# Ternary weights cut later into quarters, residual transfers and two normalisations moved, in an eight-core RWKV-style layer

## What was changed

Of the 32 ternary halves, 16 (before: 24) are made in the r, k, v stage, the next 8 in the ck stage, and the last 8 as 16 quarters of 512 columns in the cv stage, with loads and stores of their own between the loads of x1. Block 0 of X is loaded by ScalarE's queue after the last r eviction, blocks 1 and 2 after (o, 11) of the block before (was: 8). The stores of x1 leave at the end of a block, no longer every four slices. xp has four buffers (was: five). In the tail of the cv stage the gate buffers go by slice. Block 1 is normalised (z3 of n = 7) in the last stage, as block 2 was and is; the statistics of n = 7 to 10, the squares and the normalisations of that stage come later, two of the last block's four pieces behind the last fold. The f8 results have eight buffers of their own (f8t), were four shared ones.

```diff
-FF1 = 24
+FF1 = 16
+FF2 = 24
...
+    def cr_gate(s, b):
+        return b if s < SL - TAIL else s - SL + TAIL
...
-        for b in range(3):
-            e.wait_ge(s_mm, U[("o", 8, b - 1) if b else ("r", 15, 2)] + 1)
+        for b in (1, 2):
+            e.wait_ge(s_mm, U[("o", 11, b - 1)] + 1)
             for g in range(4):
                 e.dma_start(out=X[:, b, 4 * g + 1:4 * g + 5, :],
                             in_=xB[b, :, 4 * g:4 * g + 4, :]).then_inc(s_xo[b][g], 16)
-        for t in range(FF1, 32):
+        for t in range(FF1, FF2):
             tern_store(t)
-            if t + 2 < 32:
+            if t + 2 < FF2:
                 tern_load(t + 2)
+
+        def quarter_load(q):
+            if q >= 2:
+                e.wait_ge(s_tq, q - 1)
+            t = FF2 + q // 2
+            k0 = 8 * (t % 2) + 4 * (q % 2)
+            e.dma_start(out=ffq[:, q % 2, :].rearrange("p (a q) -> p a q", q=128),
+                        in_=wtf[t // 2, :, k0:k0 + 4, :]).then_inc(s_fq[q % 2], 16)
+
+        def quarter_store(q):
+            e.wait_ge(s_tq, q + 1)
+            t = FF2 + q // 2
+            k0 = 8 * (t % 2) + 4 * (q % 2)
+            e.dma_start(out=wts[t // 4, :, t // 2 % 2, k0:k0 + 4, :],
+                        in_=w_q[:, q % 2, :].rearrange("p (a q) -> p a q", q=128)
+                        ).then_inc(s_wtq[q % 2], 16)
+
+        for j in range(2):
+            e.wait_ge(s_wts[j], 16 * (FF2 // 2))
         for i in range(48):
             x1_load(e, i)
+            if i in (0, 1):
+                quarter_load(i)
+            q = (i - 6) // 2
+            if i % 2 == 0 and 0 <= q < 16:
+                quarter_store(q)
+                if q + 2 < 16:
+                    quarter_load(q + 2)
...
-            if key == ("cr", SL - TAIL + 1, 2):
+            if key == ("cv", SL - 1, 2):
                 ln_stats(7)
-            if key == ("f8", 3, 0):
+            if key == ("f8", 4, 0):
                 ln_stats(8)
-            if key == ("f8", 3, 1):
+            if key == ("f8", 9, 1):
                 ln_stats(9)
-            if key == ("f8", 3, 2):
+            if key == ("f8", 9, 2):
...
-            if w == "cr" and s >= 1:
+            if w == "cr" and 1 <= s < SL - TAIL:
                 e.wait_ge(s_ed, EV[("cv", s - 1, b)])
+            elif w == "cr" and s:
+                e.wait_ge(s_ed, EV[("cv", s, b - 1) if b else ("cv", SL - TAIL - 1, s - SL + TAIL)])
...
-                if i >= 4:
-                    e.wait_ge(s_x5, i - 3)
-                e.activation(aT[:, i % 4, lo:W], bank(key)[:, lo:W], AF.Identity,
+                if i >= 8:
+                    e.wait_ge(s_x5, i - 7)
+                e.activation(f8t[:, i % 8, lo:W], bank(key)[:, lo:W], AF.Identity,
...
+                if (w, s) == ("r", SL - 1):
+                    for g in range(4):
+                        e.dma_start(out=X[:, 0, 4 * g + 1:4 * g + 5, :],
+                                    in_=xB[0, :, 4 * g:4 * g + 4, :]).then_inc(s_xo[0][g], 16)
         for b in range(3):
             for s in range(SL):
                 if s % 2:
                     p = s // 2
                     square(3 + b, p, X[:, b, 2 * p + 1:2 * p + 3, 1 + lo_of("o", b):343], ("o", s, b))
-                if s % 4 == 3:
-                    g = s // 4
+                for g in range(4 if s == SL - 1 else 0):
...
-                if s % 2 == 0:
-                    square3(b, s - 1)
-                if b >= 1 and s == SL - TAIL + 1:
-                    math(5 + b)
-                if b == 2:
-                    for k in range(4 * (s - SL + TAIL), 4 * (s - SL + TAIL + 1)):
-                        x3(0, k)
-            square3(b, SL - 1)
-        for k in range(4 * TAIL, 16):
+                if b == 0 and s % 2 == 0:
+                    square3(0, s - 1)
+                if b == 1 and s == SL - 2:
+                    math(6)
+                    square3(1, s - 1)
+            if b == 0:
+                square3(0, SL - 1)
+        for k in range(8):
             x3(0, k)
+        square3(1, SL - 1)
+        for k in range(8, 16):
+            x3(0, k)
+        square3(2, SL - 3)
+        square3(2, SL - 1)
 
         def square5(b, s):
             lo = lo_of("f8", b)
             square(9 + b, s // 2, x4(b, s - 1, 2)[:, :, 1 + lo:343], ("f8", s, b))
 
-        for b in range(3):
-            for s in range(SL):
-                evict("f8", s, b)
-                if s % 2:
-                    square5(b, s)
-                if s == 4:
-                    math(8 + b)
-                if b == 0:
-                    for k in (2 * s % 16, 2 * s % 16 + 1):
-                        x3(1 if s < 8 else 2, k)
+        math_mean(7)
+        for i in range(48 + 4):
+            if i < 48:
+                evict("f8", i % 16, i // 16)
+            if i >= 4 and (i - 4) % 2:
+                square5((i - 4) // 16, (i - 4) % 16)
+            if i == 1:
+                math_rstd(7)
+            if i in (6, 26, 42):
+                math_mean({6: 8, 26: 9, 42: 10}[i])
+            if i in (8, 27, 43):
+                math_rstd({8: 8, 27: 9, 43: 10}[i])
+            if 4 <= i < 12:
+                x3(1, 2 * i - 8)
+                x3(1, 2 * i - 7)
+            if 18 <= i < 26:
+                x3(2, 2 * i - 36)
+                x3(2, 2 * i - 35)
...
+        def tern_quarter(q):
+            e.wait_ge(s_fq[q % 2], 16 * (q // 2 + 1))
+            if q >= 2:
+                e.wait_ge(s_wtq[q % 2], 16 * (q // 2))
+            if q >= 1:
+                e.wait_ge(s_tq, q)
+            e.tensor_scalar(fsq[:, :], ffq[:, q % 2, :], -1.0, theta[:, 0:1],
+                            ALU.mult, ALU.is_gt, saturate=False).then_inc(s_scq, 1)
+            e.wait_ge(s_scq, q + 1)
+            e.scalar_tensor_tensor(w_q[:, q % 2, :], ffq[:, q % 2, :], theta[:, 0:1], fsq[:, :],
+                                   ALU.is_gt, ALU.subtract, saturate=False).then_inc(s_tq, 1)
...
-                    for _ in range(2 if b == 0 and s < 12 else 1):
+                    if t < FF1:
...
+                q = (3 * s + b - 1) // 2
+                if (3 * s + b) % 2 and q < 16:
+                    tern_quarter(q)
...
+                if b == 1 and s == SL - TAIL:
+                    math_var(6)
+                if b == 1 and s == SL - TAIL + 1:
+                    math_shift(6)
                 if s % 2 == 0:
                     fold4(6, "cv", b, s // 2 - 1)
-                if b >= 1 and s == SL - TAIL:
-                    math(5 + b)
-                    z3(5 + b, b - 1, 0)
-                if b >= 1 and s == SL - TAIL + 1:
-                    z3(5 + b, b - 1, 1)
-                    z3(5 + b, b - 1, 2)
-                if b >= 1 and s == SL - 1:
-                    z3(5 + b, b - 1, 3)
+                if b == 1 and s >= SL - TAIL + 1:
+                    z3(6, 0, 2 * (s - SL + TAIL) - 2)
+                    z3(6, 0, 2 * (s - SL + TAIL) - 1)
             fold4(6, "cv", b, 7)
             fold_end(6 + b)
+        math_var(7)
         for b in range(3):
-            n = 8 + b
             for s in range(SL):
                 add_f8(s, b)
                 if s % 2 and s >= 3:
                     fold4(9, "f8", b, s // 2 - 1)
-                if s == 4:
-                    math(n)
-                if s in (5, 7, 9, 11):
-                    z3(n, (b + 2) % 3, s // 2 - 2)
+                if b == 0:
+                    if s == 0:
+                        math_shift(7)
+                    if s in (1, 3, 5, 7):
+                        z3(7, 1, s // 2)
+                    if s == 5:
+                        math_var(8)
+                    if s == 6:
+                        math_shift(8)
+                    if s in (9, 11, 13, 15):
+                        z3(8, 2, s // 2 - 4)
+                else:
+                    if b == 2 and s in (1, 3):
+                        z3(9, 0, 2 + s // 2)
+                    if s == 10:
+                        math_var(8 + b)
+                    if s == 12:
+                        math_shift(8 + b)
+                    if s in (13, 15):
+                        z3(8 + b, b - 1, s // 2 - 6)
             fold4(9, "f8", b, 7)
             fold_end(9 + b)
+        z3(10, 1, 2)
+        z3(10, 1, 3)
```

More of the change, by code:

```diff
@@ L167, in build_program @@
     xa = at("xa", [128, 4, 2, XP], F32, XIN)
-    xp = at("xp", [128, 5, XP], F32, XIN)
+    xp = at("xp", [128, 4, XP], F32, XIN)
+    f8t = at("f8t", [128, 8, XP], F32, XIN)
+    ffq = at("ffq", [128, 2, 512], F32, XIN + 5504)
+    fsq = at("fsq", [128, 512], FP8, XIN + 9600)
+    w_q = at("w_q", [128, 2, 512], FP8, XIN + 10112)
     ffst = at("ffst", [128, 2, 1024], F32, XIN)
@@ L211, in build_program @@
     s_xa = [sem(f"s_xa{i}") for i in range(4)]
-    s_xp = [sem(f"s_xp{i}") for i in range(5)]
+    s_xp = [sem(f"s_xp{i}") for i in range(4)]
+    s_fq = [sem("s_fq0"), sem("s_fq1")]
+    s_wtq = [sem("s_wtq0"), sem("s_wtq1")]
+    s_tq, s_scq = sem("s_tq"), sem("s_scq")
```

(70 more changed lines are left out.)

## The program it belongs to

```python
# x: (4, 2048, 2048) float32; all weights 2048 x 2048; h, h2 are layernorms, _shift moves by one token
xr, xk, xv = (mu * h + (1 - mu) * _shift(h) for mu in (mu_r, mu_k, mu_v))
r = sigmoid(xr @ Wr.T);  k = xk @ Wk.T;  v = xv @ Wv.T
ek = exp(u + k);  wkv = ek * v / (ek + 1e-8)
x1 = x + (r * wkv) @ Wout.T
h2 = layernorm(x1)
xr2, xk2 = (mu * h2 + (1 - mu) * _shift(h2) for mu in (cmu_r, cmu_k))
x2 = x1 + sigmoid(xr2 @ cWr.T) * (square(relu(xk2 @ cWk.T)) @ cWv.T)
x3 = layernorm(x + x2)
scale = mean(abs(Wf));  w_t = clip(round(Wf / (scale + 1e-10)), -1, 1)
out = layernorm(x3 + x3 @ (w_t * scale).T + bias)
```

## Baseline

| | before |
|---|---|
| time, median of 3 runs | 1134.39 us |
| profiled execution, its own time | 1132.81 us |
| span of its slowest core | 1131.3 us (cores from 1126.4) |
| TensorE matmul busy | 993.3 us, 88% |
| VectorE busy | 612.3 us, 54% |
| ScalarE busy | 426.0 us, 38% |
| VectorE for one ternary half, two passes | 0.76 us and 1.30 us |
| moved by DMA | 161.18 MB, mean 142 GB/s |
| mean granted TensorE clock, that core | 0.937 |

### Profiler output for the unedited kernel

One profiled execution on the slowest core, in us unless ns is written; L12 is line 12 of the kernel. 1 busy time (PEld: TensorE's weight loads), 2 busy tenths in 40 slices (PEclk: granted clock), 3 DMA queues, 4 the chain that ended last, 5 costly groups with the idle time before them and its releaser, 6 DMA issues.

```text
span 1131.3 us, 19210 instructions; the slowest of 8 cores (1126.4 to 1131.3 us)
## 1 busy us (share of the span) xinstructions
PE 993.3 (88%) x6374; PEld 651.5 (58%) x6374; DVE 612.3 (54%) x935; ACT 426.0 (38%) x783; POOL 104.0 (9%) x209
## 2 busy tenths in 40 slices
PE   7488829999999999929999998999999996699990
PEld 4254506666666666616656565666666664366660
DVE  0779791111115535316688879222444457767987
ACT  3569772335311111101235587611111122466341
POOL 2450001000000000200013000000000000000000
PEclk9789859999999999969999999999999998699995
DMA  9862119999957998898379723696858641200213
GB/s 222 199 163 63 51 38 180 210 235 265 219 85 168 190 212 155 154 209 274 120 166 208 130 72 70 149 210 141 188 114 192 114 96 59 75 1 1 101 76 125
DMA packets 52080, 161.18 MB, mean 142 GB/s; under 512 B 5776, under 2 KB 16144, under 8 KB 51984
## 3 DMA queue, kind: packets, MB, share of 16 engines
q0 software_dynamic: 17280, 62.92, 32.6%
q1 hardware_dynamic: 31248, 80.13, 24.1%
q10 hardware_dynamic: 3456, 16.91, 4.4%
HBM read 197.56 MB, written 21.10 MB: 193 GB/s over the span
## 4 chain that ended last, share of the span: by engine, by line
PE 61%; DVE 13%; issue 9%; DMA 8%; ACT 7%; DVEq 1%; ACTq 0%; SPq 0%; POOL 0%; POOLq 0%
PE ps L549 57%; DVE M L837 3%; DMA ffst<-wt_ffn 3%; DMA X<-xB 2%; ACT aT L678 2%; ACT aT L613 2%; DMA xa<-xB 2%; PE ps L492 2%; PE ps L487 1%; DVE X L812 1%; DVE Xh L933 1%; DVE x4b L812 1%; DMA wts<-w_t 1%; ACT Xh L685 1%; DVE S L877 1%
## 5 line engine op out<-in xcount | busy, mean ns | idle before, releaser
L549 PE MATMUL ps<-M,wsl 128*128 128x342 bf16 (+1 forms) x2304 | 339.7, 309 | 23.5 <-DVE M L837 22.5
L549 PEld LDWEIGHTS ps<-M,wsl 128*128 128x128 bf16 x2304 | 225.8, 98 | 137.2 <-issue 28.7
L549 PE MATMUL ps<-mb,wsl 128*128 128x342 bf16 (+2 forms) x1536 | 229.9, 312 | 28.3 <-DVE X L897 22.0
L549 PE MATMUL ps<-Xh,wsl 128*128 128x342 bf16 (+1 forms) x1536 | 223.6, 308 | 0.0
L549 PEld LDWEIGHTS ps<-mb,wsl 128*128 128x128 bf16 x1536 | 150.7, 98 | 107.8 <-issue 30.8
L549 PEld LDWEIGHTS ps<-Xh,wsl 128*128 128x128 bf16 x1536 | 149.7, 97 | 74.2 <-issue 0.8
L635 ACT ACTIVATE r_t<-ps 128x342 f32<-128x342 f32 (+2 forms) x96 | 43.5, 453 | 262.7 <-PE ps L549 258.4
L848 DVE TENSOR_TENSOR tmp<-ps,s_t 128x342 f32<-128x342 f32 (+1 forms) x48 | 24.6, 512 | 190.9 <-PE ps L549 166.3
L549 PE MATMUL ps<-Xh,w 128*128 128x342 bf16 (+1 forms) x768 | 115.6, 312 | 9.5 <-ACT Xh L685 9.5
L549 PEld LDWEIGHTS ps<-Xh,w 128*128 128x128 fp8e4 x768 | 75.8, 99 | 49.1 <-issue 12.3
L613 ACT ACTIVATE aT<-xa,vec,c1mug 128x342 f32<-128x342 f32 (+1 forms) x144 | 84.9, 661 | 31.8 <-DVE M L837 19.7
(11 more groups left out here) (92 smaller groups left out, 763.8 us busy)
## 6 DMA issues: line engine op xcount, KB each, us to landing
ffst<-wt_ffn SPq DMA_DIRECT2D x64, 512.0 KB, 10.1
sx<-xB SPq DMA_DIRECT2D x24, 344.0 KB, 8.0
xa<-xB SPq DMA_DIRECT2D x24, 344.0 KB, 3.4
X<-xB SPq DMA_DIRECT2D x12, 688.0 KB, 12.9
x1s<-X ACTq DMA_DIRECT2D x12, 688.0 KB, 10.2
xp<-x1s SPq DMA_DIRECT2D x48, 172.0 KB, 4.1
wsl<-wt_r POOLq DMA_DIRECT2D x16, 512.0 KB, 10.2
wsl<-wt_k POOLq DMA_DIRECT2D x16, 512.0 KB, 10.3
```

The lines of the kernel that those rows point to most:

```text
L549: mm = e.matmul(bank(key)[:, lo:W], lhs[:, k, :], rhs, start=(k == 0), stop=(k == CH - 1))
```

## Timing with the edit

Change in run time: -2.2%.

The changed kernel takes 1109.36 us, the median of 4 runs, against 1134.97 us (4 runs). The ratio is 0.9775, with a 95% interval of 0.9756 to 0.9795: it is faster, by 25.6 us between the medians. Executions in which the cores of one die ran at a lower clock, such as one of these four at 1261.87 us, are in the medians but left out of every ratio here; the other three have a median of 1108.77 us. The profiled execution took 1109.95 us; its slowest core, core 3, has a span of 1108.4 us, and the spans of the cores now run from 1098.3 to 1108.4 us (before: 1126.4 to 1131.3). The mean granted clock of core 3 is 0.950.

The account below looks back on a forecast made before the run. TensorE was taken to bound the kernel over most of its span; 1134.4 us minus 19 at the output stage's start and minus 15 at the value stage's end gave about 1100 us, range 1089 to 1117.

Parts of the forecast that it names:

- both terms: Start of the output stage, where TensorE stands still: minus 19 us; end of the value stage, waiting for VectorE: minus 15 us.
- the gap is a wait for X: Output stage start: X, loaded about 25 us sooner with eight halves gone, lands before banks fill; minus 19 of 22.0 us.
- I give back 3 us to the weights: Output stage start: DMA was full and output weights must now arrive in pace; 3 us of the gain given back.
- 20 us back, 5 us given up, minus 15: End of the value stage: 20 of 22.5 us lost come back, VectorE's fuller last stage costs 5 us; minus 15 us.
- The sixteen ternary quarters cost nothing: In the 200 us cv stage: some 17 us more VectorE work, under half busy there, adds nothing.
- Half hidden: Last stage: two normalisation quarters (6.3 us) after the last fold, half hidden behind the final statistics; plus 5 us.
- For about 1140 us: Output weights and residual stores starve TensorE as long as the gap, late VectorE adds 15 us; chance of slower 0.04.

## Review

### Why the prediction came out as it did

**The cause of the gain, stated outright.** The changed kernel takes 1109.4 us, not 1135.0, ratio 0.9775. Two things make it, and each brings about half. In the stretch before and within the output stage the DMA engines were full (a share of 1.03 while TensorE stood still for 22.0 us): moving ternary halves out of it brings 7.4 us when done alone, moving transfers (an earlier load of the first residual block, later loads of the other two, later stores of x1) 6.1 us when done alone, both together 13.8 us. And at the end, VectorE no longer normalises a second block while TensorE waits for its folds: TensorE's waits from the last units of the value stage until the wait for the last statistics fall from 20.6 us (11.2 for VectorE, 9.4 for ScalarE's bf16 copies) to 3.5 us. With the end put back as it was, the kernel took 1120.6 us, so the end brings 11.7 us. Which single step within the end brings how much was read from the trace and not run apart.

**The total (1100 us, range 1089 to 1117): inside the range, 9.4 us too low.** The signs and places of both terms were right, and both were put too large: 34 us were forecast and 25.6 measured, 19 against 13.8 and 15 against 11.7. That the time is inside owes something to the width of the range, as one of the two mechanisms was told only in part.

**Step that was only half right: the gap is a wait for X.** The prediction said that the first eviction waits for the residual block X, whose load stands behind 24 ternary halves, and that, issued about 25 us sooner and with eight halves gone, it lands in time and 19 of 22 us come back. The load was issued 26 us sooner (458.5 against 484.7 us), and the wait for X went. But this took the wait that ended last for most of the cause. With that load alone moved to ScalarE's queue, the wait for X fell from 22.0 us to nothing and the kernel gained only 1.8 us (1132.65 us): TensorE then waited 14.9 to 18.2 us by core for the output weights and reached the statistics of block 0 at 542.09 us, before at 542.15. With the load put back on the old queue in the changed kernel, behind 16 halves, it left at the same moment and the time stayed (1108.4 us). So which queue issues the load is worth nothing there; the bytes that must pass in that stretch are what counts. The prediction took eight halves out of it, but the term has nothing for the later loads of the other two blocks and the later stores of x1, which bring 4.3 us. The page *DMA: Bandwidth & Descriptors* of the Trainium skill states in its section on rules for kernel authors that spreading DMAs over several issuing engines does not help bandwidth, since all run on the same 16 DMA engines and interleave. The run with the load alone moved agrees, with 1.8 us.

**Step mis-sized: "I give back 3 us to the weights".** The prediction saw the DMA share at 1.03 and named the danger, and gave it 3 us. On the slowest core of the changed kernel it cost 5.9 us of waiting for output weights in three waits, and 2.7 us more in granted clock (0.84 from 514 to 530 us: 80 matmuls took 14.47 us there, 11.78 us at full clock in the kernel with only the ternary work moved). That the weights compete for bandwidth is shown: with 2.1 MB of the residual's first block left out, no core waited for them, the statistics of block 0 came at 519.07 us, not at 527.85, so 8.8 us sooner, and the kernel took 1103.65 us. The cores differ in it: those with 1.5 to 2.9 us of this wait have spans of 1098.3 to 1101.7 us, those with 4.4 to 5.9 us have 1104.4 to 1108.4. Not all of the distance is this wait: core 5, the fastest, entered the output stage at 468.27 us and core 3 at 472.04. As the metric is the slowest core, the worst of eight counts.

**What the prediction left out: what the stores of x1 cost ScalarE.** The changed kernel reaches the statistics of block 0 14.3 us sooner, but only 10.1 us of that are left behind the wait for ScalarE's ck result: the wait for VectorE's fold grew from 1.94 to 3.91 us, that for ScalarE from 2.73 to 4.94 us. The change issues the four stores of a block in a row on ScalarE's queue at the end of the block. They take 2.6 to 2.7 us there, a single one took 0.33 us, and ScalarE is idle for 1.97 and 2.15 us behind them, just when VectorE and TensorE need its results: about the 4.2 us that were lost. With only the ternary work moved and the stores spread as before, both waits are as before on all eight cores (1.8 and 2.7 us), though the stage starts sooner; with only the transfers moved they are 3.5 to 4.7 and 4.3 to 5.7 us. The prediction knew the burst of stores only as DMA traffic. No run has the loads late and the stores spread, so what the late stores save in traffic, against this cost, is open.

**The end: "20 us back, 5 us given up, minus 15".** The mechanism was right. TensorE got 21.4 us back, of which 1.9 us are a wait at 1034.43 us, behind the stretch that the prediction looked at; that leaves about 19.5. What stayed is a wait of 3.49 us for VectorE's fold, and none for the bf16 copies, for which 2 us had been set aside. The part given up was put too small: 8.6 us. The last unit ends at 1070.5 us, but VectorE has its folds only at 1083.7 us, so the last statistics wait 13.34 us (before 8.45), 4.9 us more; and the two quarters of a normalisation behind the last fold push the closing arithmetic by 3.7 us. VectorE had been near its limit in that stage (82.29 of 95 us busy before), and four more quarters of a block, 12.6 us, came on top. VectorE at the end, kernel after, last fold, first pass of the two quarters, the arithmetic that had to wait for them:

```profile
1083.57 0.51 DVE L973 TENSOR_TENSOR S<-S 128x342 f32<-128x342 f32 x1
1083.99 1.58 DVE L883 TENSOR_TENSOR x4b<-x4b,al 128x1368 f32<-128x1368 f32 x1
...
1090.36 0.51 DVE L867 SCALAR_TENSOR_TENSOR al<-be,ps 128x342 f32<-128x342 f32 x1
```

From the last fold to that arithmetic it is 6.8 us; in the kernel before it was 3.0 us (1110.14 to 1113.17). "Half hidden" was the right word for the 6.3 us, but the folds' own delay was not counted.

**"The sixteen ternary quarters cost nothing": held.** VectorE's busy time rose by 12.2 us per 100 us of the cv stage; TensorE ran 692 matmuls in 100 us as before.

**"For about 1140 us": did not come.** The strongest way to the slower side was that weights and stores starve TensorE as long as the gap had been. That is nearly what happens when only the first block's load is moved (1132.65 us), as nothing then leaves the stretch; the change as a whole takes enough traffic out.

### What to carry to other kernels

When an engine waits for a transfer and the DMA share beside the wait is at 1.0, the wait's name may tell only which transfer was served last. Here, moving that one forward passed the wait to the next in line (22.0 us for the residual became 14.9 to 18.2 us for the weights); what helped, and is to be tried first, is to count all bytes due in that stretch and take some out of it, by doing background work elsewhere and by letting loads and stores with late deadlines start later. But look at what else the issuing engine has to do: four stores in a row held ScalarE for about 2 us, twice in TensorE's path. Size the gain by the next wait in each stage behind it, and on the slowest core; and when work of a side engine is moved off the path into a stage where it is already nearly full, expect it back at the end of that stage.

### What the runs showed of the hardware that was not expected

A complete exchange of one wait for another: 22.0 us of waiting for X became 18.2 us of waiting for weights on the slowest core, and the point behind both, on the slowest core of either kernel, moved by 0.06 us. The seven short waits, 3.8 us less in sum, cost as much as the one long one because the clock fell behind them: after waits of 5.42 and 3.19 us, units of 16 matmuls took 4.37 and 3.78 us, at 2.48 us otherwise, and the granted clock was 0.83 and 0.77 in the two windows, between the two levels of 1.2 and 2.4 GHz (0.5 and 1.0). The page *TensorE: Matmul & The Clock Gate* of the Trainium skill has, in its section on what is actually happening, an engine that falls to the lower level when idle; these rows agree. In the kernel with all transfers moved and 24 halves, waits of up to 3.39 us between 486 and 514 us left the granted clock at 1.00.

Four stores of 688 KB, issued in a row on ScalarE's queue, took 2.57 and 2.74 us to issue, and ScalarE did nothing else for about 2 us; stores issued one at a time took 0.33 us each.

The changed kernel, with the same input sizes on every core, showed waits for output weights from 1.5 to 5.9 us by core in one execution. From 486 to 514 us the DMA engines of all eight are full (shares of 1.00 to 1.03), but the cores that waited 1.5 to 2.9 us moved 235 to 260 GB/s and those that waited 4.4 to 5.9 us 212 to 225 GB/s. So full engines did not move the same on every core; why, and how much of it is a different mix of transfers, no run separates.
